# The last normalisation of the first layers: from VectorE and GpSimd to GpSimd alone

## The diff under test

Before, DVE centred the tile and multiplied it by the scale row in one step; GpSimd multiplied by the reciprocal root per token, and then added the shift row. After, GpSimd subtracts the mean and multiplies by the reciprocal root in one step (`tensor_scalar`, two of 128x256), then multiplies by the scale row and adds the shift row (two `tensor_tensor` of 128x512). The semaphore `t2` now says that GpSimd has read `x2`, and DVE waits on it before it writes `x2` again a turn later.

```diff
                 elif st_ == SUM_VAR:
+                    dve.wait_ge(s["t2"], n)
                     token_variance(l, i, 0)
                     centre(l, x2[l], x1[l], rows[:, ROWS["gamma1"], :], 0, "t1")
...
                 elif st_ == VAR3:
                     token_variance(l, i, 1)
-                    dve.wait_ge(ada_in[l], 16 * i + 16)
-                    centre(l, z[l], x2[l], adab[l][:, 0, :], 1, "t2")
...
                 elif st_ == X3:
 
-                    pool.wait_ge(s["t2"], n)
                     wait_apart(pool, s["rstd3"], n)
                     for q in range(TC):
-                        last = pool.tensor_scalar(z[l][:, q, :], z[l][:, q, :], rs[l][:, 1, q:q + 1], 0.0, ALU.mult, ALU.add)
-                    last.then_inc(s["t2s"], 1)
+                        last = pool.tensor_scalar(z[l][:, q, :], x2[l][:, q, :], mv[l][:, 1, q, 0:1], rs[l][:, 1, q:q + 1],
+                                                  ALU.subtract, ALU.mult)
+                    last.then_inc(s["t2"], 1)
+                    pool.wait_ge(ada_in[l], 16 * i + 16)
+                    pool.wait_ge(s["t2"], n + LANES_A)
+                    pool.tensor_tensor(z[l][:, :, :], z[l][:, :, :], adab[l][:, 0:1, :].to_broadcast([P, TC, D]),
+                                       ALU.mult).then_inc(s["t2s"], 1)
                     pool.wait_ge(s["t2s"], n)
                     pool.tensor_tensor(t["x3"][:, bass.ds(LANES_A * i + l, 1), :, :].rearrange("p o c d -> p (o c) d"),
                                        z[l][:, :, :], adab[l][:, 1:2, :].to_broadcast([P, TC, D]),
                                        ALU.add).then_inc(s["x3"], 1)
 
+            pool.sem_inc(s["t2"], LANES_A)
             run_stages(pool, stage)
```

## What the kernel has to compute

```python
def _ln(x):
    m = jnp.mean(x, axis=-1, keepdims=True)
    v = jnp.var(x, axis=-1, keepdims=True)
    return (x - m) / jnp.sqrt(v + EPS)
...
emb = jax.nn.silu(_sin_emb(timestep)) @ W_ada + b_ada
scale, shift = jnp.split(emb[:, None, :], 2, axis=-1)
x = _ln(src) * (1.0 + scale) + shift
```

## Where the time went without the edit

| | |
|---|---|
| time, median of 3 (lowest to highest) | 893.43 us (891.24 to 893.94) |
| the profiled execution: its own time, its span | 895.5 us, 893.8 us |
| VectorE (DVE) busy over the span | 658.4 us (74%) |
| GpSimd (POOL) busy over the span | 631.1 us (71%) |
| TensorE (PE) busy over the span | 785.0 us (88%) |
| 150 to 190 us: DVE, PE, POOL, ScalarE (ACT) busy, of 40 us | 37.91, 32.32, 24.73, 23.12 |
| first and last centring of `a_z` on DVE | 88.8 us, 263.7 us |

### Profiler output for the unedited kernel

The page is one execution under the profiler, slowest core; times in us unless marked ns, Lnnn a source line. Parts: engine busy times, 40 slices in busy tenths (PEclk is TensorE's granted clock), DMA queues, the critical chain, the costliest instruction groups (busy, mean ns, idle before and its releaser), DMA issues. The chain is left out here.

```text
span 893.8 us, 21736 instructions
## 1 busy us (share of the span) xinstructions
PE 785.0 (88%) x7349; PEld 679.8 (76%) x7350; DVE 658.4 (74%) x2217; ACT 580.7 (65%) x1250; POOL 631.1 (71%) x527
## 2 busy tenths in 40 slices
PE   3679779778846999999999999999995999999996
PEld 1657668666735787887888788878773999999996
DVE  4367997998763898997999899989974555555541
ACT  2035556555613888887888788889873766666662
POOL 1133665666557999999999999999981255665563
PEclk9589999989986999999999999999998899999999
DMA  7600111100007556555665555565510000000000
GB/s 275 222 23 26 42 43 35 47 17 21 25 1 231 169 192 192 158 190 160 191 205 177 173 180 181 183 203 156 183 59 1 1 23 23 23 23 23 23 24 24
DMA packets 90001, 92.75 MB, mean 104 GB/s; under 512 B 7532, under 2 KB 85268, under 8 KB 89780
## 3 DMA queue, kind: packets, MB, share of 16 engines
q1 hardware_dynamic: 87860, 87.36, 31.0%
q10 hardware_dynamic: 1728, 3.15, 1.1%
q0 software_dynamic: 320, 1.05, 0.3%
HBM read 87.32 MB, written 4.23 MB: 102 GB/s over the span
## 5 line engine op out<-in xcount | busy, mean ns | idle before, releaser
L1283 POOL TENSOR_TENSOR b_bias<-b_bias,b_mask_sum 128x1024 f32<-128x1024 f32 x128 | 302.0, 2394 | 5.5 <-DMA b_bias<-in_fside_Bx16xSxS 4.2
L1100 ACT ACTIVATE b_prob<-b_prob,b_lowest 128x256 f32<-128x256 f32 x512 | 227.9, 504 | 20.4 <-DVE b_lowest L1193 19.5
L1193 DVE CUSTOM_DVE_ANT_0 b_prob<-ps,b_bias 128x256 f32<-128x256 f32 x512 | 193.3, 419 | 34.0 <-PE ps L1002 24.5
L1013 PE MATMUL ps<-ident,b_prob 128*128 128x128 f32 x1024 | 143.0, 281 | 3.4 <-ACT b_prob L1100 2.2
L1013 PEld LDWEIGHTS ps<-ident,b_prob 128*128 128x128 f32 x1024 | 115.4, 143 | 18.6 <-issue 9.2
L1201 DVE COPY b_pT<-ps 128x512 f32<-128x512 f32 x128 | 87.5, 683 | 2.1 <-PE ps L1013 1.6
L1107 ACT ACTIVATE b_pT<-ps 128x512 f32<-128x512 f32 x128 | 75.7, 591 | 18.5 <-PE ps L1013 18.5
L1002 PE MATMUL ps<-b_k_apart,b_q 32*128 32x512 f32 x768 | 63.7, 433 | 15.4 <-issue 9.5
L379 PE MATMUL ps<-c_h_part,w_ff 128*128 128x256 f32 x256 | 74.2, 290 | 0.8 <-DVE c_h_part L1449 0.8
L380 PE MATMUL ps<-c_h_part,w_ff 128*128 128x256 f32 x256 | 73.5, 287 | 0.0
L381 PE MATMUL ps<-c_h_part,w_ff 128*128 128x256 f32 x256 | 73.4, 287 | 0.0
(11 more groups left out here) (200 smaller groups left out, 2135.9 us busy)
## 6 DMA issues: line engine op xcount, KB each, us to landing
b_bias<-in_fside_Bx16xSxS SPq DMA_DIRECT2D x64, 1024.0 KB, 5.3
x_lane<-in_x SPq DMA_DIRECT2D x16, 256.0 KB, 2.7
out<-c_rot SPq DMA_DIRECT2D x16, 256.0 KB, 2.1
a_ada<-ada_scratch ACTq DMA_DIRECT2D x12, 256.0 KB, 3.1
b_ff_raw<-in_ff SPq DMA_DIRECT2D x8, 256.0 KB, 5.3
rows<-in_rows SPq DMA_DIRECT2D x1, 1152.0 KB, 12.3
p_w<-in_L_cond_W SPq DMA_DIRECT2D x1, 1024.0 KB, 9.4
w_sr_w<-in_sr_w SPq DMA_DIRECT2D x2, 512.0 KB, 7.9
```

Source lines behind the costliest of these rows:

```text
L1013: last = pe.transpose(ps[:, T_BANK + x % 2, j * P:(j + 1) * P], prob[:, x % NP_, j * P:(j + 1) * P], t["ident"][:, :])
L1100: act.activation(prob[:, r, j * S:(j + 1) * S], prob[:, r, j * S:(j + 1) * S], ACT.Exp, bias=lowest[:, r, j:j + 1], scale=-1.0).then_inc(e ...
L1193: dve.tensor_tensor_reduce(prob[:, r, j * S:(j + 1) * S], ps[:, S_BANK + e, j * S:(j + 1) * S], bias[:, y % BURSTS, 2 * e + j, :], -1.0, 3 ...
L1283: last = pool.tensor_tensor(part, part, mask_sum[b % LANES][:, c:c + 1, :].to_broadcast([P, BU, S]), ALU.add)
```

## Timing with the edit

New time over old: 1.0265, so slower.

| | before | after |
|---|---|---|
| time, median | 893.30 us | 916.81 us (915.12 to 918.18) |
| span of the profiled execution | 893.8 us | 915.5 us |
| 160 to 200 us: DVE, POOL busy, of 40 us | 37.84, 24.87 | 36.78, 30.98 |
| the first layers' last store to `x3` ends | 266.8 us | 289.6 us |

The changed kernel is slower: ratio 1.0265, 95% interval 1.0243 to 1.0288. The first layers end 22.8 us later, and the rest of the program takes about as long as before (its end comes 21.7 us later).

The account below looks back on a forecast made before the run. It took DVE as the busiest engine in the first layers, held up by GpSimd's operations and reciprocal roots; +4, -2.5 and +1.4 us made about +3 us, so 896.5 us, range 887 to 904.

Parts of the forecast that it names:

- The sum: First layers: +4 us from late roots, -2.5 us from periods with a GpSimd gap, +1.4 us at the end: +3 us.
- The term for the added tensor_tensor: GpSimd, per sequence: one more 128x512 operation of 1.26 us, with its semaphore some 1.4 us, delaying roots and the last sequence.
- five periods with a gap of GpSimd: Some 5 periods where GpSimd idles 1.34 us ahead of L780, takes the extra work in, and DVE may win 0.5 us each.
- The late root: Next normalisation's reciprocal root: 0.8 us of slack against 1.4 us more work; period 11.87 to about 12.5 us, about 7 periods.
- VectorE standing still: 128x1 step at 158.54 us: takes 0.80 instead of about 0.2 us during GpSimd's tensor_tensor; the added one makes that stretch longer.
- The gain on VectorE: Centring taken off DVE, 0.87 us per sequence: at most 16 x 0.85 us = 14 us won if DVE alone set the pace.
- The end: Last sequence of the first layers: it ends on GpSimd, so the added operation gives another +1.4 us.

## Looking back

### Why the prediction was wrong

The forecast was 896.5 us, 3 us slower; the kernel took 916.81 us against 893.30, 23.5 us slower. The direction held, the forecast having given it a chance of 0.48. The sum was mis-sized about eightfold.

**The main cause.** The change adds 2.8 us of work per sequence to GpSimd, ahead of small operations whose results VectorE needs, and VectorE pays for it: it stands still during GpSimd's operations, and it waits for reciprocal roots queued behind them. The added work has two parts, each measured alone. The tensor_scalar with subtract and multiply takes 1.224 us per 128x256 instead of 0.478, twice per sequence; with multiply and add put back in the changed kernel, and the subtraction left out, it took 902.23 us, 14.6 us less. The added tensor_tensor of 1.27 us cost 12.3 us when it was put into the kernel before alone (906.22 against 893.92 us). Taking the step off VectorE gave back only 3.7 us (890.24 us with it gone and nothing added). The medians form a ladder, 893.9, 890.2, 902.2, 916.8 us: -3.7 + 12.0 + 14.6 = +22.9 us.

**The step that failed: the new form of tensor_scalar was put at nothing.** The forecast gave the change one new GpSimd operation and charged nothing for the fused one, without a reason. Its rows were 2.6 times as long, 1.5 us per sequence, and this is the largest term of all, 14.6 us. It comes with subtract and multiply: with a constant as the second number and the subtraction kept, the rows stayed at 1.148 us; with two columns under multiply and add they took 0.558 us. Whether it is the subtraction, the multiplication behind it, or the tile that the column is read from was not separated.

**The term for the added tensor_tensor was too small, and its path was wrong.** The forecast put it at 5.4 us gross: seven periods longer by 0.6 us each because the root comes late (+4), and 1.4 us at the end; 12.0 and 12.3 us were measured. Against this it set 2.5 us won in five periods with a gap of GpSimd, so its sum was 3 us; the kernel that matches that sum, the changed one with the short tensor_scalar, was 8.3 us slower (902.23 against 893.92 us). The late root did not happen there. In the kernel before with the tensor_tensor added alone, a short period went from 11.87 to 13.22 us while the root still came 0.8 us before VectorE took it: GpSimd had been idle for 0.19 us until VectorE's own variance step released the root, and the forecast's row of the trace before says the same. The whole 1.35 us is VectorE standing still, 1.93 us against 0.58. Over the first layers, with the tensor_tensor alone, the steps concerned were busy for 51.5 us instead of 41.2, and VectorE waited 2.2 us for roots instead of 1.5. That the longer periods absorb the extra work was right: the four of 12.97 us or more did not grow, and came out 2.0 us shorter in all.

**VectorE standing still: right as a mechanism, and larger than said.** The forecast read from one 128x1 step that took 0.80 instead of 0.22 us that VectorE stops while GpSimd is in a tensor_tensor, and then gave that no term of its own. In the changed kernel such time is 2.31 us in the period looked at, against 0.58 before, and the longer tensor_scalar pushes the tensor_tensor operations to where VectorE has its two centring steps of 128x256 (1.96 instead of 0.88 us). A step with one of its inputs in PSUM kept its length: the one at 165.48 us took 0.74 us in the middle of such an operation. The Trainium skill, page SBUF — State Buffer, section Who interferes with whom, says that a VectorE instruction with two SBUF inputs contends with a GpSimd instruction that reads SBUF, and one with at most one such input, outside its two-port modes, does not; by that rule, the trace agrees for these steps and tensor_tensor. The 128x2 variance step has one SBUF input and stood still too (0.63 instead of 0.17 us); no run shows which mode it was in. Under GpSimd's 2.43 us of subtract and multiply the picture is mixed: a 128x1 step with two SBUF inputs at 162.49 us kept its 0.22 us, but with the stage moved later in GpSimd's order a 128x512 step with two SBUF inputs took 0.91 instead of 0.75 us inside such an operation (164.95 us).

**Standing still is not the whole cause.** The rival theory, that only the time in tensor_tensor counts, is refuted by the 14.6 us that went with the longer tensor_scalar alone. In the traces, the long form adds 7.3 us to the steps that stand still (59.0 us against 51.7) and 6.0 us to the waits for roots (7.8 us against 1.8), most of these at the end. This is a division by what the profiles book, and not by experiment: in the changed kernel the roots come 0.29 and 0.27 us ahead of the VectorE steps that take them, so if VectorE did not stand still there it would soon wait for them instead.

**The gain on VectorE.** The forecast put it at 14 us at most. Alone it is 3.7 us. VectorE idles ahead of the addition that follows the removed step, 0.44 or 0.85 us in the steady periods and 4.0 us in all, with no engine releasing it. That this is the read of the route and the branches, formerly covered by the centring, was argued from the code and not tried by itself.

**The end.** The forecast had 1.4 us. From the last bias addition to the end of the last store to `x3` it is 29.3 us against 23.1, so 6.2 us: the last store stands behind 2.43 + 1.27 us of work instead of 0.93, and VectorE twice waits more than 3 us (3.53 and 3.27) for a root of 128x2 elements queued behind another sequence's last stage.

**What stays open.** With the same work moved seven slots later in GpSimd's order the kernel took 907.89 us, so the place in the queue explains only part of the loss. And 2.3 us of the profiled difference lie ahead of the first changed operation: the first of the sixteen bias additions starts near 58 us in five of the eight profiles and near 60.7 us in three, those of the changed kernel, of the tensor_tensor added alone, and of the subtraction with a constant. In these three, 32 matmuls of TensorE in the conditioning part, whose code the change does not touch, take 7.01 us instead of 3.9 to 4.4; the clock granted to them was 1.00 (2.4 GHz), so it does not show the reason. Whether that belongs to the kernel or to the execution was not found out, so up to 2.3 us of the 14.6 and of the 12.3 us may not be costs of the operation named; the two kernels behind the 12.0 us both start at 58.3 us. Single profiles differ besides: with the second column, a little more work, the sixteen sequences took 182.1 us against 185.4.

### What to carry to other kernels

Before work is moved to an engine that is "only 62% busy", look at how its idle time is cut up and at what stands behind the new work in its order. Here gaps of 1.3 to 2.5 us could not hold a stage of 5 us, and small reciprocal roots that the busiest engine waits for came later. Give a stall that a row shows a term of its own: one more tensor_tensor of 1.27 us per sequence left the roots in time in the short periods and still cost 12 us. And price a fused operation by a row of its own form: on GpSimd a tensor_scalar with subtract and multiply took 2.4 times one with multiply and add of the same shape. A step removed from a full engine can leave part of its time behind as idle time ahead of the next.

### What the runs showed of the hardware

- GpSimd's tensor_scalar on 128x256 float32: 0.478 us for multiply by a column and add a constant, 0.558 us for multiply and add with a column for each, 1.148 us for subtract a column and multiply by a constant, 1.224 us for subtract and multiply with a column for each. The Trainium skill, page GPSIMD Engine Reference, section 4.1 Engine selection, calls one-input elementwise work on GpSimd roughly line-rate; the rows with multiply and add fit that (0.478 us, where VectorE's scalar_tensor_tensor of that shape took 0.479), those with subtract and multiply do not, and there the measurement decides.
- VectorE stands still behind GpSimd's short tensor_scalar too: in the run with the second column a 128x1 step that usually takes 0.22 us started at 166.47 us, took 0.45 us and ended at 166.92, as the tensor_scalar pair did (165.81 + 1.10 = 166.91). Under the slow form of the changed kernel such a step, at 162.49 us, kept its 0.22 us. That form is not free of it: in the run with the stage later in GpSimd's order a 128x512 step of VectorE that started at 164.95 us inside it took 0.91 instead of 0.75 us.
